# One store for the transposed rows of two groups in the list passes of a graph network

**Profile.** One profiled execution on the slowest core, in us unless ns is written; L12 is line 12 of the kernel. 1 busy time (PEld: TensorE's weight loads), 2 busy tenths in 40 slices (PEclk: granted clock), 3 DMA queues, 4 the chain that ended last, 5 costly groups with the idle time before them and its releaser, 6 DMA issues.

```text
span 7288.3 us, 89520 instructions
## 1 busy us (share of the span) xinstructions
PE 4167.5 (57%) x17611; PEld 2170.1 (30%) x17775; DVE 5597.9 (77%) x15054; ACT 2911.5 (40%) x4131; POOL 3910.1 (54%) x3913
## 2 busy tenths in 40 slices
PE   1176777753776898789798432332222332218888
PEld 1143444431443555455455200000000000014444
DVE  8688888878777888788788687887778888875622
ACT  0010000012444555455455366666456666505300
POOL 3366556641556466466466777776477777520000
PEclk6577667766888899899899655555555555559899
DMA  3265555533887788688688443334234444363365
GB/s 112 78 201 188 184 182 188 186 123 110 254 265 246 203 253 256 185 253 269 179 268 263 131 127 112 110 112 119 89 101 118 119 120 126 112 250 144 117 225 198
DMA packets 591505, 1252.79 MB, mean 172 GB/s; under 512 B 98642, under 2 KB 318536, under 8 KB 577666
## 3 DMA queue, kind: packets, MB, share of 16 engines
q1 hardware_dynamic: 452498, 929.31, 37.5%
q0 software_dynamic: 138480, 318.26, 17.0%
HBM read 732.89 MB, written 815.78 MB: 212 GB/s over the span
## 4 chain that ended last, share of the span: by engine, by line
PE 33%; DVE 26%; issue 18%; ACT 9%; DMA 6%; POOL 5%; DVEq 3%; SPq 1%; ACTq 0%; POOLq 0%; PEldq 0%
PE PS L1069 11%; ACT X L848 5%; PE PS L1097 4%; PE PS L1081 4%; DMA GS<-srt_src 4%; PE PS L1291 4%; DVE GS L1319 3%; DVE GS L1872 2%; PE PS L1168 2%; DVE X L1319 2%; PE PS L1158 2%; DVE xT L1322 2%; PE PS L1262 2%; POOL R L679 2%; PE PS L1267 2%
## 5 line engine op out<-in xcount | busy, mean ns | idle before, releaser
L679 POOL DMA_INDIRECT GS<-table,idx x2352 | 2286.9, 972 | 980.6 <-issue 699.8
L1097 PE MATMUL PS<-X,xT 128*128 128x288 bf16 (+1 forms) x1484 | 627.6, 524 | 1500.8 <-ACT X L851 1408.6
L1069 PE MATMUL PS<-GS 128*128 128x512 fp8e4 x4992 | 1286.5, 396 | 157.4 <-DVE GS L1722 75.5
L1751 DVE TENSOR_TENSOR_SCAN xT<-GS,xT,PS 128x512 f32<-128x512 bf16 x828 | 1055.3, 1275 | 232.5 <-PE PS L1069 229.2
L874 ACT COPY GS<-PS 128x512 f32<-128x512 f32 x832 | 486.7, 585 | 925.7 <-PE PS L1081 891.5
L679 POOL DMA_INDIRECT R<-vrow,Hx x600 | 634.2, 1057 | 387.3 <-DMA vrow<-GS 212.1
L679 POOL DMA_INDIRECT ad_e<-vrow,Hx x600 | 645.4, 1076 | 339.3 <-issue 176.5
L860 ACT COPY GS<-GS 128x768 bf16 x832 | 691.4, 832 | 214.6 <-issue 111.1
L848 ACT ACTIVATE X<-edges,key_col 128x800 bf16<-128x800 int16 x756 | 706.9, 949 | 3.5
L851 ACT ACTIVATE X<-X,small 128x800 bf16<-128x800 bf16 x756 | 705.3, 946 | 0.0
L1097 PEld LDWEIGHTS PS<-X,xT 128*128 128x128 bf16 x1512 | 100.2, 110 | 2027.3 <-issue 1210.8
(11 more groups left out here) (422 smaller groups left out, 6090.4 us busy)
## 6 DMA issues: line engine op xcount, KB each, us to landing
adj<-aggT SPq DMA_DIRECT2D x209, 1600.0 KB
vrow<-GS SPq DMA_DIRECT2D x832, 256.0 KB
GS<-adj SPq DMA_DIRECT2D x100, 1600.0 KB, 7.6
runs<-GS SPq DMA_DIRECT2D x112, 952.0 KB, 4.0
GS<-srt_keep SPq DMA_DIRECT2D x208, 512.0 KB
GS<-hot_rows SPq DMA_DIRECT2D x156, 512.0 KB
runs<-GS SPq DMA_DIRECT2D x112, 448.0 KB, 2.8
runs_cf<-GS SPq DMA_DIRECT2D x112, 448.0 KB, 4.6
```

The lines of the kernel that those rows point to most:

```text
L679: gp.indirect_dma_start(out=dst, out_offset=None, in_=src, in_offset=bass.IndirectOffsetOnAxis(ap=ix, axis=0)).then_inc(s, 16)
L1069: ins = nc.tensor.matmul(PS[:, i % 4, :], h_stage[i % 4][:, (m * SPLIT + q) * D:(m * SPLIT + q + 1) * D], hot[i % 8][:, m * GR:(m + 1) * G ...
L1097: ins = nc.tensor.matmul(PS[:, bank + j, 0:n_col], lo_hot[:, t, :], keys[t][:, 512 * j:512 * j + n_col], start=(t == 0), stop=(t == GE - 1))
L1751: vec.tensor_tensor_scan(V_sb[b], keep_row[i % 8], PS[:, b, :], V_sb[(i - 1) % 4][:, GR - 1:GR] if i else -BIG, ALU.min, ALU.max).then_inc ...
```

**Timings so far.**

| | before |
|---|---|
| median of 3 runs | 7309.02 us (7302.6 to 7324.55) |
| profiled execution | 7290.11 us, span 7288.3 us |
| busy PE, DVE, ACT, POOL | 57%, 77%, 40%, 54% |
| DMA over the span | 212 GB/s of HBM traffic |
| row copies (line 874) | 832, from 1749.4 to 4066.7 us, 585 ns each at the median |
| row stores (line 542) | 832 of 256 KB |

**Reference program.**

```python
def _max_agg_conv(x, src, dst, W, b, n_nodes):
    h = jnp.einsum('nd,od->no', x, W) + b
    m = jax.ops.segment_max(h[src], dst, num_segments=n_nodes)
    return jnp.where(jnp.isneginf(m), 0.0, m)
...
for i in range(N_LAYERS - 1):
    x = jax.nn.silu(_max_agg_conv(x, src, dst, Ws[i], bs[i], n))
x = _max_agg_conv(x, src, dst, Ws[N_LAYERS - 1], bs[N_LAYERS - 1], n)
```

**Change tried.** Two neighbouring row buffers are seen as one tile of two groups, and one transfer of 512 KB stores both. It is issued after the second copy, in front of each even group. Two semaphores count the stores where four did, and the copies and GpSimd's waits use them.

```diff
+        T_pair = [GS[:, 4096 + h * 2 * GR:4096 + (h + 1) * 2 * GR].rearrange("p (g e) -> p g e", g=2) for h in range(2)]
...
-        row_stored = [sem(f"row_stored{b}") for b in range(4)]
+        row_stored = [sem(f"row_stored{h}") for h in range(2)]
...
                 def store_rows(i):
-                    sp.wait_ge(group_sb, z * NGR + i + 1)
-                    sp.dma_start(vrow[P + i * GR:P + (i + 1) * GR, :].rearrange("(p j) f -> p (j f)", j=4), T_sb[i % 4]).then_inc(row_stored[i % 4], 16)
+
+                    h = i // 2 % 2
+                    sp.wait_ge(group_sb, z * NGR + i + 2)
+                    sp.dma_start(vrow[P + i * GR:P + (i + 2) * GR, :].rearrange("(g p j) f -> p g (j f)", p=P, j=4),
+                                 T_pair[h]).then_inc(row_stored[h], 16)
...
-                    if i:
-                        store_rows(i - 1)
+                    if i >= 2 and i % 2 == 0:
+                        store_rows(i - 2)
...
-                store_rows(NGR - 1)
+                store_rows(NGR - 2)
...
-                    for b in range(4):
-                        gp.wait_ge(row_stored[b], 16 * (z * (NGR // 4) + SEG // 4 * (r + 1)))
+                    for h in range(2):
+                        gp.wait_ge(row_stored[h], 16 * (z * (NGR // 4) + SEG // 4 * (r + 1)))
...
-                        act.wait_ge(row_stored[i % 4], 16 * (n // 4))
+                        act.wait_ge(row_stored[i // 2 % 2], 16 * (n // 4))
```

**Outcome.** New time over old: 1.0027, so close to no change.

| | before | after |
|---|---|---|
| median | 7311.22 us (20 runs) | 7330.7 us (20 runs, 7321.54 to 7343.82) |
| ratio | | 1.0027 (95% interval 1.002 to 1.0033) |
| profiled execution | 7290.11 us | 7331.27 us |
| pass 0, first row copy to last | 595.6 us | 577.0 us |
| pass 1 | 512.4 us | 530.3 us |

What follows compares the result with a forecast made beforehand. Pass 0 was taken as bound by a loop through the transfers, the other three passes by TensorE at about 2.1 us a group. Terms -29 + 16 + 21 + 4 = +12 us on 7309; predicted 7318 us, range 7272 to 7365.

Steps and rivals of the forecast that it cites:

- Both halves of the mechanism: Pass 0 gains about 29 us from the moved store; passes 1 to 3 lose 16 and 21 us to waits for stores.
- 29 us of gain: Pass 0: with no store directly before the load request every fourth group, 14 us and 15 us are gained.
- 15 us for loads that land earlier: Pass 0: loads land some 0.3 us earlier each round because 256 KB fewer stand just ahead, 15 us gained.
- 14 us for requests that go out earlier in 20 rounds: Pass 0: the load request leaves 0.7 us earlier in about 20 of 52 rounds, 14 us gained.
- 0.1 us of stall in each of 156 rounds: Passes 1 to 3: copies wait for a store issued three groups earlier, not four; allowance of 16 us lost.
- 21 us more in ten places: Where ScalarE already waited 31.8 us for stores behind a block of counts, each place loses 2.1 us more slack.
- a pair's landing at 3.5 to 5.5 us: Passes 1 to 3: a 512 KB store lands in 3.5 to 5.5 us, so it should mostly just fit.
- the stretch the forecast read: Timeline from one copy's end near 2614 us to the third after it at 2620.19: 5.4 us free for a store.
- 4 us for passes ending later: End of each pass: it comes about 1 us later, 4 us lost.

**Why the prediction was right, and where it was off.**

The change stores two groups by one transfer, after the second copy. The forecast was 7318 us (its terms sum to +12 us, or 7321), in a range of 7272 to 7365; 7330.7 was measured, 0.27% slower, inside the range and on the forecast side. Both halves of the mechanism were as forecast, a gain in pass 0 and a loss in passes 1 to 3. That the sum came so near is in part luck: the loss was priced from landings that were not those of the stores.

**The main cause.** In passes 1 to 3 the store of the third and fourth of every four groups (4q+2 and 4q+3) is issued behind the load for the next groups and lands too late for the third copy after it. There it takes 6.7 us to land at the median, where the third group's single store, in front of the load, took 3.1. ScalarE's waits for stores rose from 31.8 to 262.2 us, TensorE's waits for the staging copy behind them from 21.0 to 90.1 (73.0 to 112.6 with its waits that have no named releaser, so a part took the place of those), and the three passes took 1596.3 us against 1547.0. With the same pairs and twice the buffers no copy waited for a store, the passes took 1539.6 us, and the kernel was 0.5% faster than the one before (0.9953, interval 0.9939 to 0.9966). That run leaves width, place and traffic as they are and takes only the wait away.

**What makes the wait costly is more than the place.** With single stores, a semaphore for each and only the place changed (the load requested in front of the third store) ScalarE waited 184.9 us but the passes took 1544.0 us, nothing lost. With two single stores issued together after the second copy they took 1562.4 us, and with one transfer for both 1596.3. So the place alone costs nothing; issuing the first group's store a group later costs about 18 us, and freeing its buffer only when both groups have landed about 34 more. The pass times rest on one trace each, but the medians agree: 0.9962, 0.9984 and 1.0027 of the time before are steps of about 16 and 31 us.

**Order on the queue.** A store of 256 KB took 3.1 us to land at the median in front of the load and 6.6 behind it, one of 512 KB 3.8 and 6.7: where it stands weighs more than how wide it is. The Trainium skill, "DMA: Bandwidth & Descriptors", section "Queues, rings and completion order", says that each DMA engine consumes the descriptors of a ring in their order; the trace agrees as far as these landings go. Putting the pair ahead of the load is no way out: ScalarE's waits fell to 26.9 us, but TensorE then waited for the load itself: its waits at the gathers without a named releaser rose from 52.0 to 201.9 us, 192.2 of them ending within 1 us behind a load's landing, and the kernel lost 3.5%.

**Pass 0: right in kind, measured smaller.** The forecast had 29 us of gain from the store that no longer stands in front of the load; 18.6 were measured between the two traces, and since that of before lies 21 us below its median, the usual gain may be larger. That it is the place and not the number of transfers two runs show: requesting the load before the third store, with all stores single, took pass 0 from 595.6 to 582.0 us, and two transfers at the pair's place to 578.8, against 577.0 with one. Of the two terms, 15 us for loads that land earlier fits, though the 0.3 us a round behind it came from no row: 40 landings on the pass's chain sum to 274.8 us before and 260.0 after, 14.8 less. The other, 14 us for requests that go out earlier in 20 rounds, was too high in its count: the store stood in front of the load in 15 rounds of the chain and now in none, about 11 us at the forecast's 0.75 a round. The two come to some 26 us, so other pieces of the chain grew by about 7; which is not shown.

**Passes 1 to 3: a landing taken from the wrong rows.** The forecast allowed 0.1 us of stall in each of 156 rounds and 21 us more in ten places where ScalarE already waited, 37 us in all, against 49.3 in the traces. It put a pair's landing at 3.5 to 5.5 us, from a summary (2.4 to 5.5 us before) that it read as that of the stores. The summary holds none of them: in the lists of transfers the row stores carry no landing, and of what reads or writes `vrow` only some of GpSimd's gathers do. By their semaphores the stores of 256 KB took 5.1 us at the median of passes 1 to 3, and those behind the load 6.6; the pair behind the load took 6.7, more than the 5.4 us that were free in the stretch the forecast read. So not ten places were late but 107 of 156 rounds. The cost stayed near the forecast all the same because a wait of ScalarE is not yet a wait of TensorE: 262.2 us of the one made 90.1 of the other. Whether 37 was too low cannot be told: the 12 us are within what the trace of before can be off by. That ScalarE was late where a block of counts goes ahead was not tested by a run of its own.

**The end of the pass.** The forecast had 4 us for passes ending later. Between the last copy of a pass and the first of the next the three gaps were 53.6, 62.7 and 58.3 us before and 58.6, 59.7 and 58.8 after, 2.5 more in all and of both signs, so the term is not borne out.

**Wide transfers.** The Trainium skill, "DMA: Bandwidth & Descriptors", section "Bandwidth", advises batching transfers to 1 MiB or more. The 512 KB here stay below that size, and no run here tests it. Nothing here shows a gain from 512 KB over 256 KB: pass 0 took 577.0 us with one and 578.8 with two at the same place, and passes 1 to 3 were 34 us longer with one. What pass 0 gained came from the order of requests.

**What stays open.** Storing only the first two of every four groups as a pair made pass 0 longer than before (611.5 us), which the place of the third store does not explain; that trace lies 18 us above the median of its runs. In the same run passes 1 to 3 took 1561.1 us, 14 more than before, with 54.1 us of waits for stores against 31.8; this too is within what single traces differ by. In pass 0 TensorE's granted clock, a mean over stretches at its two levels (1.2 and 2.4 GHz), was 0.90 of full speed before and 0.93 after, and its busy time fell from 447.3 to 436.1 us; how much of the pass's gain runs through that was not separated.

**What to carry to other kernels.**

Merging two stores has a price that is read from the buffers: the first half is issued later, is freed only with the second, and the deadline is one group nearer, so count the buffers again (doubling the ring turned 0.27% slower into 0.5% faster). Before a landing time is used for a deadline, check whose landings the summary holds, and take those of a transfer at the same place in the queue (3.1 us in front of the load, 6.6 behind it). Where the gain comes from a request that is no longer held up, move the request instead: putting the load in front of one store, with nothing merged, gave 0.4%. Read a wait at the engine that bounds the stage; most of ScalarE's wait was slack.

**What was not expected of the hardware.**

A store's place in SyncE's order counted for more than its size: in passes 1 to 3 one of 256 KB landed after 3.1 us at the median in front of 1 MB of loads and after 6.6 behind them, and twice the size added 0.7 and 0.1 us. Requesting the load one group later and behind the store was far worse than the late store: 3.5% of the kernel, with passes of 600 to 610 us in place of 530 to 534.
